# First layer's output turned by VectorE block transposes and on-chip transfers instead of TensorE

## The edit

The first layer's output is no longer turned by TensorE. ScalarE applies the relu, VectorE transposes each 32x32 block of the tile (`turn_blocks`), and four transfers per graph from SBUF to SBUF move the blocks to their partitions (`turn`). The features then lie in another order over partitions, so the host hands W2 over transposed in that order (`quarters`), gamma and beta as columns. The low parts of the turned tiles are made by GpSimd, not by VectorE. W2 times gamma is centred by a product with a matrix of -1/512, and beta's term is a product with ones. b1 and b2 come as one row and are spread over the partitions by products with a row of ones, in place of broadcast loads; gamma and beta are not broadcast either. PSUM: `t_ps` is gone, `a_ps` has two buffers, and each of the two y and o tiles has a bank of its own. The high and low parts of the scaled H are cut from the product itself, not by cutting the factor. Each semaphore counts one tile's work. The variance of some tiles moves from ScalarE to VectorE. The order of work of all engines is new.

```diff
 @@ setup
-        y_ps = ps("y_ps", [P, B, D])
-        o_ps = ps("o_ps", [P, B, D])
+        y_ps = ps("y_ps", [P, DH])
+        o_ps = ps("o_ps", [P, DH])
+        y_of = (y_ps[:, 0:D], s_ps[:, 0, 0:D])
+        o_of = (o_ps[:, 0:D], s_ps[:, 1, 0:D])
 @@ sync
+            def turn(n):
+                for b in range(B):
+                    sp.wait_ge(blocks_made[b], n + 1)
+                    if n >= RING:
+                        sp.wait_ge(tlo_made[b], n - RING + 1)
+                for i in range(QB):
+                    sp.dma_start(turned[:, n % RING, i], blocks_turned[i * Q:(i + 1) * Q, n % RING]).then_inc(turn_landed[n], 16)
...
             load_x(1)
-            sp.dma_start(b1_all[:], b1_b2[0:DH].partition_broadcast(P)).then_inc(b1_loaded, 16)
             load_adj(2)
             load_x(2)
-            sp.dma_start(w2_in[:], w2).then_inc(w2_loaded, 16)
-            sp.dma_start(gamma_all[:], gamma.partition_broadcast(P)).then_inc(gamma_loaded, 16)
+            sp.dma_start(w2t_in[:], w2t).then_inc(w2_loaded, 16)
             load_adj(3)
             load_x(3)
-            sp.dma_start(beta_all[:], beta.partition_broadcast(P)).then_inc(beta_loaded, 16)
-            sp.dma_start(b2_all[:], b1_b2[DH:DH + D].partition_broadcast(P)).then_inc(b2_loaded, 16)
+            turn(0)
+            turn(1)
+            turn(2)
+            turn(3)
 @@ gpsimd
+            def cut_t(n, b):
+                pool.wait_ge(thi_made[b], n + 1)
+                pool.tensor_tensor(by_quarter(t_lo[:, n % RING, b]), by_feature(n, b),
+                                   by_quarter(read(t_hi[:, n % RING, b])), ALU.subtract).then_inc(tlo_made[b], 1)
 @@ scalar
             def cut_t(n, b):
-                act.wait_ge(t_turned, tile(n, b))
+                act.wait_ge(turn_landed[n], 16 * QB)
                 if n >= RING:
-                    act.wait_ge(y_done, tile(n - RING, b))
-                act.activation(t_hi[:, n % RING, b], t_ps[:], ACT.Relu).then_inc(thi_made, 1)
+                    act.wait_ge(y_done[b], n - RING + 1)
+                act.activation(by_quarter(t_hi[:, n % RING, b]), by_feature(n, b), ACT.Copy).then_inc(thi_made[b], 1)
 @@ vector
+            def cut_edges(n, e):
+                dve.wait_ge(htbhi_made[e], n + 1)
+                dve.scalar_tensor_tensor(out=HTb_lo[:, n, e, 0:C], in0=read(HT[:, n, e]), scalar=be[:, n, e:e + 1],
+                                         in1=read(HTb_hi[:, n, e, 0:C]), op0=ALU.mult,
+                                         op1=ALU.subtract).then_inc(htblo_made[e], 1)
+            def turn_blocks(n, b):
+                dve.wait_ge(relu_made[b], n + 1)
+                if n >= RING:
+                    dve.wait_ge(turn_landed[n - RING], 16 * QB)
+                dve.transpose(in_blocks(n, b), hid[:, n % RING, b]).then_inc(blocks_made[b], 1)
-            def cut_t(n, b):
-                dve.wait_ge(thi_made, tile(n, b))
-                dve.scalar_tensor_tensor(out=t_lo[:, n % RING, b], in0=t_ps[:], scalar=0.0,
-                                         in1=read(t_hi[:, n % RING, b]), op0=ALU.max,
-                                         op1=ALU.subtract).then_inc(tlo_made, 1)
 @@ tensor
+            def spread_b1():
+                pe.wait_ge(biases_loaded, 16)
+                pe.matmul(z_ps[:, 0], ones[0:1], biases[:, 0:DH], start=True, stop=True).then_inc(b1_spread, 1)
-            def turn_hidden(n, b):
-                pe.wait_ge(pre_made, tile(n, b))
-                if n + b >= 1:
-                    pe.wait_ge(tlo_made, tile(n, b) - 1)
-                for h in range(HB):
-                    mm = pe.transpose(t_ps[:, h], pre[:, n % RING, b, h * P:(h + 1) * P], ident[:])
-                mm.then_inc(t_turned, 1)
+            def average_g():
+                pe.wait_ge(consts_made, 5)
+                pe.wait_ge(gain_summed, 1)
+                pe.matmul(gain_mean_ps, averager[:], gain_sum[:], start=True, stop=True).then_inc(gain_averaged, 1)
+                pe.wait_ge(beta_summed, HB)
+                pe.matmul(beta_w2_ps, ones[:], beta_sum[:, HB - 1], start=True, stop=True).then_inc(beta_spread, 1)
```

More of the change, by code:

```diff
@@ L3, with hypergraph_kernel @@
 from contextlib import ExitStack
-def hypergraph_kernel(nc, x, adj_t, w1t, w2, b1_b2, gamma, beta, out):
+def hypergraph_kernel(nc, x, adj_t, w1t, w2t, b1_b2, gamma_beta, out):
     f32 = mybir.dt.float32
@@ L25, in hypergraph_kernel @@
     ROOT = DH ** -0.5
-    assert C == B * P and D == B * P and (N, B) == (4, 2)
+    SQUARED = {(0, 1), (1, 1), (2, 1)}
+    assert C == B * P and D == B * P and (N, B) == (4, 2) and HB == QB
     ctx = ExitStack()
@@ L37, in sem, with pair @@
             return ctx.enter_context(nc.semaphore(name))
-        ident = sb("ident", [P, P])
+        def pair(name):
+            return [sem(f"{name}{b}") for b in range(B)]
         ones = sb("ones", [P, P])
+        averager = sb("averager", [P, P])
         minus_half = sb("minus_half", [P, B])
@@ L44, in hypergraph_kernel @@
         w1t_lo = sb("w1t_lo", [P, B, DH], f32r)
[L45 to L48, removed]
+        w2t_in = sb("w2t_in", [P, HB, D])
+        affine = sb("affine", [P, 2, HB])
+        half_affine = sb("half_affine", [P, 2, HB])
+        gain = sb("gain", [P, HB, D])
+        gain_pairs = sb("gain_pairs", [P, HB // 2, D])
+        gain_sum = sb("gain_sum", [P, D])
+        beta_sum = sb("beta_sum", [P, HB, D])
         g_hi = sb("g_hi", [P, HB, D], f32r)
         g_lo = sb("g_lo", [P, HB, D], f32r)
+        biases = sb("biases", [1, DH + D])
         b1_all = sb("b1_all", [P, DH])
[L52 to L56, removed]
+        b2_half = sb("b2_half", [P, D])
         beta_w2 = sb("beta_w2", [P, D])
@@ L81, in hypergraph_kernel @@
         hid = sb("hid", [P, RING, B, DH])
-        bn_h = sb("bn_h", [P, N, 6])
+        blocks_turned = sb("blocks_turned", [P, RING, QB, B, P])
+        turned = sb("turned", [P, RING, QB, B, HB, Q])
+        bn_h = sb("bn_h", [P, N, B, 6])
         mv_h = sb("mv_h", [P, N, B, 2])
@@ L129, in hypergraph_kernel @@
         glo_made = sem("glo_made")
[L130 to L135, removed]
+        ht_made = pair("ht_made")
         be_made = sem("be_made")
[L137 to L140, removed]
+        htbhi_made = pair("htbhi_made")
@@ L185, in read, with squared_so_far, bn_so_far, in_blocks @@
             return cut.bitcast(f32)
[L187 to L196, removed]
+        def squared_so_far(n):
+            return sum((m, 1) in SQUARED for m in range(n + 1))
+        def bn_so_far(n, b):
+            return sum((m, b) not in SQUARED for m in range(n + 1))
+        def in_blocks(n, b):
+            return blocks_turned[:, n % RING, :, b]
+        def by_feature(n, b):
+            return turned[:, n % RING, :, b].rearrange("p i h q -> p h i q")
+        def by_quarter(cut):
+            return cut.rearrange("p h (i q) -> p h i q", i=QB)
         block = ctx.enter_context(nc.Block())
@@ L352, in cut_w1, with halve_affine, weigh_gain, keep_beta @@
                 act.activation(w1t_hi[:, b], w1t_in[:, b], ACT.Copy).then_inc(w1hi_made, 1)
-            def cut_s(n, b=None):
-                part = slice(0, B) if b is None else slice(b, b + 1)
-                act.wait_ge(s_done, B * (n + 1) if b is None else tile(n, b))
-                act.activation(S_hi[:, n, part], s_ps[:, part, 0:C], ACT.Copy).then_inc(shi_made, 1)
+            def halve_affine():
+                act.wait_ge(affine_loaded, 16)
+                act.activation(half_affine[:], affine[:], ACT.Copy, scale=HALF).then_inc(affine_halved, 1)
+            def weigh_gain(h):
+                act.wait_ge(w2_loaded, 16)
+                act.wait_ge(affine_halved, 1)
+                act.activation(gain[:, h], w2t_in[:, h], ACT.Copy, scale=half_affine[:, 0, h:h + 1]).then_inc(gain_made, 1)
+            def keep_beta():
+                act.wait_ge(beta_spread, 1)
+                act.activation(beta_w2[:], beta_w2_ps, ACT.Copy).then_inc(beta_kept, 1)
+            def cut_g(k):
+                part = slice(2 * k, 2 * k + 2)
+                act.wait_ge(centred, k + 1)
+                act.activation(g_hi[:, part], gain[:, part], ACT.Copy).then_inc(ghi_made, 1)
+            def cut_s(n, b):
+                act.wait_ge(s_done[b], n + 1)
+                act.activation(S_hi[:, n, b], s_ps[:, b, 0:C], ACT.Copy).then_inc(shi_made[b], 1)
             def cut_a(n):
@@ L446, in _ @@
-            cut_t(1, 0)
-            hidden_mean(0)
-            cut_s(3)
-            relu(1, 0)
-            hidden_squares(0)
-            relu(1, 1)
-            hidden_mean(1)
+            weigh_gain(0)
+            weigh_gain(2)
+            weigh_gain(3)
+            weigh_gain(1)
+            cut_row0(3)
+            cut_a(1)
+            scale_edges(2, 1)
+            scale_edges(2, 0)
+            scale_edges(3, 1)
+            scale_edges(3, 0)
+            relu(0, 0)
+            relu(0, 1)
@@ new lines, in _ @@
+            cut_x(3)
+            keep_beta()
```

(193 more changed lines are left out.)

676 lines of the change are left out of this document (303 added, 373 removed).

## The computation

```python
def hypergraph_conv(x, adj, W, b):
    H = (adj != 0).astype(x.dtype)
    w = adj.reshape(N, -1)[:, :C]          # the first row of adj
    xw = x @ W.T
    Dn = 1 / (H @ w)                       # 0 where the sum is 0
    Be = 1 / H.sum(axis=1)
    m = Be[:, :, None] * (H.T @ xw)
    return Dn[:, :, None] * (H @ m) + b

h = relu(hypergraph_conv(x, adj, W1, b1))          # 256 -> 512 features
h = layer_norm(h, gamma, beta)
y = hypergraph_conv(h, adj, W2, b2) + x            # 512 -> 256 features
out = layernorm(x + y)                             # x: (32, 256, 256)
```

## The kernel as it stood

| | us |
|---|---|
| time (median of 3) | 63.03 |
| span of the profiled execution (slowest core) | 62.7 |
| TensorE busy, 10 to 20 us | 7.46 |
| TensorE busy, 20 to 30, 30 to 40, 40 to 50 us | 9.94, 10.00, 9.97 |
| TensorE's last product starts | 55.60 |
| VectorE, ScalarE, GpSimd busy in all | 46.7, 33.9, 27.6 |
| two warm-up products, plain float32, 128 columns (at 8.92 us) | 0.61 |

### Its profile

The page is one execution under the profiler, slowest core; times in us unless marked ns, Lnnn a source line. Parts: engine busy times, 40 slices in busy tenths (PEclk is TensorE's granted clock), DMA queues, the critical chain, the costliest instruction groups (busy, mean ns, idle before and its releaser), DMA issues.

```text
span 62.7 us, 1131 instructions; the slowest of 8 cores (60.0 to 62.7 us)
## 1 busy us (share of the span) xinstructions
PE 50.3 (80%) x340; PEld 45.7 (73%) x340; DVE 46.7 (75%) x145; ACT 33.9 (54%) x78; POOL 27.6 (44%) x43
## 2 busy tenths in 40 slices
PE   3999688699269999999999999999999999460000
PEld 3997576688067788999898999979999997450000
DVE  0089699232999999999969999498995986959500
ACT  2550267830825798847991890277780948260600
POOL 5118009960090010080972596029449694807400
PEclk9999999999999999999999999999999999999555
DMA  0895994799991000000000000000000000404062
GB/s 0 212 209 61 206 312 111 133 308 284 370 350 41 0 10 0 0 0 0 0 0 0 0 16 0 0 0 0 0 0 0 0 10 0 167 0 167 5 240 94
DMA packets 3030, 5.19 MB, mean 83 GB/s; under 512 B 336, under 2 KB 976, under 8 KB 3024
## 3 DMA queue, kind: packets, MB, share of 16 engines
q1 hardware_dynamic: 2880, 4.98, 29.3%
q10 hardware_dynamic: 144, 0.13, 0.6%
HBM read 4.06 MB, written 1.05 MB: 82 GB/s over the span
## 4 chain that ended last, share of the span: by engine, by line
PE 56%; DMA 18%; DVE 8%; SPq 5%; issue 4%; POOL 2%; POOLq 1%; DVEq 0%
DMA adj_in<-adj_t 18%; PE y_ps L781 16%; PE z_ps L781 14%; PE o_ps L781 8%; PE t_ps L842 6%; PE a_ps L781 5%; PE s_ps L781 5%; DVE res L584 2%; SPq L209 1%; SPq L206 1%; DVE HT L487 1%; POOLq L29 1%; DVE pre L549 1%; POOL rstd_o L271 1%; DVE S_lo L515 1%
## 5 line engine op out<-in xcount | busy, mean ns | idle before, releaser
L266 POOL TENSOR_TENSOR y_lo<-y_all,y_hi 128x256 fp32r<-128x256 f32 x8 | 5.8, 739 | 5.4 <-ACT y_hi L396 5.4
L392 ACT ACTIVATE t_hi<-t_ps 128x512 fp32r<-128x512 f32 x8 | 4.8, 597 | 5.6 <-PE t_ps L842 5.6
L487 DVE TENSOR_SCALAR_CACHE_REDUCE HT<-adj_in 128x256 fp32r<-128x256 f32 x8 | 3.0, 415 | 6.3 <-DMA adj_in<-adj_t 6.3
L252 POOL TENSOR_TENSOR skip<-x_in,b_all 128x512 f32<-128x512 f32 x4 | 5.2, 1291 | 3.5 <-ACT b_all L348 3.5
L787 PE MATMUL o_ps<-ones 128*128 128x128 f32 x26 | 5.4, 382 | 1.0 <-POOL ones L278 1.0
L238 POOL TENSOR_TENSOR x_lo<-x_in,x_hi 128x512 fp32r<-128x512 f32 x4 | 5.1, 1287 | 2.3 <-ACT x_hi L344 2.3
L549 DVE SCALAR_TENSOR_TENSOR pre<-z_ps,dn,b_all 128x512 f32<-128x512 f32 x8 | 5.8, 741 | 0.1
L787 PEld LDWEIGHTS o_ps<-ones 128*128 128x128 f32 x26 | 5.0, 287 | 1.0 <-POOL ones L278 1.0
L400 ACT ACTIVATE res<-res,shift_o,rstd_o 128x256 f32<-128x256 f32 x6 | 3.3, 593 | 4.4 <-DVE shift_o L606 4.4
L567 DVE SCALAR_TENSOR_TENSOR t_lo<-t_ps,t_hi 128x512 fp32r<-128x512 f32 x8 | 5.5, 682 | 0.2
L257 POOL TENSOR_TENSOR HTb_lo<-adj_in,HTb_hi 128x2 fp32r<-128x2 f32 x4 | 0.8, 210 | 10.3 <-ACT HTb_hi L329 8.1
(11 more groups left out here) (104 smaller groups left out, 147.1 us busy)
## 6 DMA issues: line engine op xcount, KB each, us to landing
x_in<-x SPq DMA_DIRECT2D x4, 256.0 KB, 9.1
adj_in<-adj_t SPq DMA_DIRECT2D x3, 256.0 KB, 11.3
out<-res SPq DMA_DIRECT2D x3, 256.0 KB, 2.2
w1t_in<-w1t SPq DMA_DIRECT2D x2, 256.0 KB, 7.0
w_in<-w SPq DMA_DIRECT2D x1, 512.0 KB, 12.1
b_all<-b_b SPq DMA_DIRECT2D x1, 256.0 KB, 9.9
gamma_all<-gamma SPq DMA_DIRECT2D x1, 256.0 KB, 11.8
beta_all<-beta SPq DMA_DIRECT2D x1, 256.0 KB, 10.5
```

The lines of the kernel that those rows point to most:

```text
L252: pool.tensor_tensor(skip[:, n], x_in[:, n], b2_all[:].unsqueeze(1).broadcast_to([P, B, D]), ALU.add).then_inc(skip_made, 1)
L266: pool.tensor_tensor(y_lo[:, n, b], y_all[:, n % RING, b], read(y_hi[:, n, b]), ALU.subtract).then_inc(ylo_made, 1)
L392: act.activation(t_hi[:, n % RING, b], t_ps[:], ACT.Relu).then_inc(thi_made, 1)
L487: dve.tensor_scalar(HT[:, n, e], adj_in[:, n, e], 0.0, FEW, ALU.not_equal, ALU.add, accum_out=counts[:, n, e:e + 1]).then_inc(ht_made, 1)
```

## Expected

The prediction took TensorE to bound the kernel and summed 63.0 - 3.6 (TensorE work) - 0.9 (earlier load) + 1.0 (stalls) - 0.5 (banks, last products) = 59.0 us, range 56.5 to 61.8.

## Measured

The kernel now needs 8.8% more time.

The kernel after takes 68.38 us (median, 68.32 to 68.85), the kernel before 63.06 us in the same comparison: a ratio of 1.088, interval 1.083 to 1.093. It is slower by 5.3 us. The profiled execution spans 66.6 us against 62.7.

The account below looks back on a forecast made before the run.

Parts of the forecast that it names:

- TensorE bounds the kernel: Where the change acts, TensorE was taken as the limit, busy 9.94, 10.00 and 9.97 us of the stretches from 20 to 50 us.
- VectorE's bill called even: On VectorE, block transposes at about 0.7 us each were to cost what it saves on residues at 0.68 each.
- Taking 3.6 us off TensorE: Net saving on TensorE's path: transposes and gain and beta groups removed, two float32 products of about 1.0 us added.
- I charge 1.0 us of stalls: Added for reordered products that mostly, but not always, have enough other work to hide GpSimd's residues and the transfers.
- The way I named to the other side: GpSimd falls behind, the last two graphs' projections each wait 2 to 3 us for residues; about 64.5 us, slower 0.09.
- That load should land about 1 us sooner: The adjacency load of 11.34 us, with broadcasts gone from its queue, lands about 1 us earlier, mostly reaching the waiting TensorE.
- The 0.9 us in the sum: Gain subtracted in the forecast for the earlier adjacency load, most of which should reach TensorE, which waited about 2 us.
- an estimate of 2.3: Transfers of turned blocks land about 2.3 us after issue; four issues in a row add about 1.3.
- The 0.5 us for separate banks and staggered last products: Separate banks and staggered last products were to give perhaps 0.5 us back.

## Afterwards

### Why the prediction was wrong

The prediction was 59.0 us with a chance of 0.88 for faster; the kernel takes 68.4, against 63.1 before.

**Main cause.** VectorE's operations that read two tensors from SBUF are held while GpSimd has an instruction running, and the change put more of both side by side, in the stretch where TensorE waits for VectorE. It made the low part of the scaled H from two SBUF tensors (0.48 us alone, 1.07 in the mean), added sums for beta of the same kind, and moved GpSimd's sums of x and half of b2 into the early stretch. With GpSimd's large early work left out (13.4 us of sums and residues, the products reading other tiles in their place) and VectorE's instructions the same in number and shape, the kernel took 64.16 us in place of 68.38, and those eight operations 3.5 us in place of 8.3. VectorE's busy time fell from 52.6 to 47.2 us, and TensorE took over the chain of waits 4.27 us earlier. With only the sums of x and b2 left out, for which no product waits, it took 66.78.

These 4.2 us are what GpSimd's early work costs the kernel after. They are not measured as a difference between the two kernels: the kernel before has the same sums and residues, at other places (its first sum of x and b2 at 26.86 us, after at 8.60), and they were not left out there. Its trace shows holds too; two of them are shown below.

The Trainium skill, page "SBUF — State Buffer", section "Who interferes with whom", states this rule: an instruction of VectorE with two SBUF inputs contends with one of GpSimd that reads SBUF, one in a two-port mode with GpSimd altogether, and whoever starts first has the shared pair of ports for the whole instruction. The traces agree: a subtraction of two elements per partition cost 1.18 us beside a GpSimd sum and 0.16 us without one, while the operation with one of its large inputs in PSUM kept its 0.74 us in every kernel. Operations with a single SBUF tensor can be held too: the first product for beta (`w2t_in` times a column) took 1.25 us after, and 0.34 with GpSimd's early work left out.

**The step that failed: "TensorE bounds the kernel", with VectorE's bill called even.** TensorE was full in the kernel before (9.94 of 10 us from 20 to 30 us), but VectorE beside it was busy 9.82 of 10. Taking 3.6 us off TensorE could bring little there unless VectorE got lighter too. I set block transposes (0.69 us each, as estimated) against residues (0.68) and let every operation keep its duration. VectorE's busy time rose from 46.7 to 52.6 us, it stood full from 20 to 45 us, and its share of the chain of waits went from 8% to 34%. The count of its work was not far off: with GpSimd's early work left out the same instructions were busy 47.2 us. What the bill lacked was the time for which they are held.

**"I charge 1.0 us of stalls", for GpSimd's load.** The durations were right (1.29 us per residue), the mechanism was not: I asked whether GpSimd would be late, not what it would do to VectorE. The term of 1.0 us stands against about 4 us of holds. The warning stood in the trace of before:

```profile
4.98 1.24 DVE L500 TENSOR_TENSOR be_lo<-be,be_hi 128x2 fp32r<-128x2 f32 x1
...
8.69 0.16 DVE L500 TENSOR_TENSOR be_lo<-be,be_hi 128x2 fp32r<-128x2 f32 x1
...
9.56 1.68 DVE L509 TENSOR_SCALAR HTb_lo<-HT,be_lo 128x256 fp32r<-128x256 f32 x2
...
16.74 0.35 DVE L509 TENSOR_SCALAR HTb_lo<-HT,be_lo 128x256 fp32r<-128x256 f32 x1
```

(start us, us, instruction.) The 1.24 and the 1.68 lie beside residues of GpSimd, the other two do not. The way I named to the other side, projections waiting for residues at the end, is not what happened: no wait of TensorE ends with a residue of a turned tile.

**Not in the prediction: the clock.** The broadcasts of the biases were replaced by products whose left operand has one row, and behind them TensorE's granted clock was 0.50 to 0.57 from 8 to 18 us on six of the eight cores, which is its lower level for nearly all of that stretch. With the same products over all 128 rows it was 1.00 on all eight up to 12 us, and 0.83 to 1.00 over the whole stretch. Alone that brought no more than 0.6 us, which is within the uncertainty; with GpSimd's early work out it brought 1.6 (64.16 to 62.60). The Trainium skill, page "TensorE: Matmul & The Clock Gate", Part 1, describes such a gate, with two states (1.2 and 2.4 GHz) that follow TensorE's activity; the two levels in these traces agree.

**"That load should land about 1 us sooner."** Right for the load, and it was more: its first column was cut at 13.42 us, where before the load had been waited for until 15.34. The 0.9 us in the sum were not earned, since VectorE took it up at 15.52.

**The transfers.** Right: 2.6 us to landing against an estimate of 2.3, mostly covered. Leaving them out altogether brought 0.7 us, within the uncertainty. The 0.5 us for separate banks and staggered last products were not measured.

**What stays open.** With GpSimd's early work left out and the bias products over all rows the kernel is at 62.6 us, hardly better than before (ratio 0.989) though it leaves out work that before has, and not at 59. VectorE is still busy 9.99 of 10 us from 20 to 30 us, and the hold remains beside GpSimd's residues of the turned tiles from 30 us on (two operations of 128x2 elements took 0.91 and 1.00 us there). How much of the missing 3.6 us is VectorE's own work, how much the remaining hold and how much the fixed order was not separated.

### What to carry to other kernels

Before work is moved off the busiest engine, read the second busiest in the same stretch: if it is nearly full there, as here (9.82 of 10 us), the gain can be lost unless it gets lighter too. Work on GpSimd can be paid twice: once there and once in the VectorE operations beside it that read two SBUF tensors, however small; so look for groups whose mean is well above their shortest instance, and lay such operations where GpSimd is idle or one operand is in PSUM. A product of one row that spreads it over partitions can leave TensorE at its lower clock, as it did here; try it over all rows, with zeros.

### What the hardware showed that was not expected

- A VectorE subtraction of 128x2 elements took 1.18 us beside a GpSimd sum and 0.16 us without one. It ended together with GpSimd's sum (1.27 us): the hold goes by what is left of GpSimd's instruction, not by the size of the one that waits.
- After two float32 products with a left operand of one row, TensorE ran at 0.51 of its clock for 10 us, though it was busy 8 of them. That is core 4; with all rows its granted clock in the same stretch was 1.00, and 0.83 to 0.90 on the other seven.
- The records of the granted clock can miss it: on the slowest core they read 1.00 while products of 256 columns started 0.21 us apart, as at the lower level, and not 0.12 us, as later on.
